# Attention with a pre-norm and a ternary second layer: reordered issue of small steps

## The edit

The five operations that make the band of the distance bias move into `emit_band`, called after the statistics of strip 7 are applied. In the first two chunks `ln_stats`, `ln_rs` and `ln_apply` are emitted ahead of more of the projections, more projections are cut into halves, and the transpose of strip 3 is evicted by ScalarE. The DMA transposes of f of chunk 0 (`ftrans`) are spread into stage 1. The loads 5 to 7 of the second layer's weight are emitted behind the DMA transposes of the rows of stage 2, and `quant` and `scale_prep` some slots later. In the second phase `ffn` and `final` go from place 7 to place 13 of a strip, and in its first strip the maxima and the sums come a few places later.

```diff
-        DVE.op(lambda e, w: e.tensor_scalar(
-            band[:, :], band[:, :], col(ROWB), -float(MAXD - 1),
-            ALU.subtract, ALU.add))
...
+        def emit_band():
+
+            DVE.op(lambda e, w: e.tensor_scalar(
+                band[:, :], band[:, :], col(ROWB), -float(MAXD - 1),
+                ALU.subtract, ALU.add))
...
+            er_free[0] = (DVE.last(),)
...
         fproj(0, 0, 0)
         xtrans(2)
         fproj(0, 1, 0)
-        xtrans(3, DVE)
+        xtrans(3)
+        ln_stats(4)
+        fproj(0, 2, 0)
         fproj(0, 0, 1)
-        fproj(0, 1, 1)
-        ln_stats(4)
-        fproj(0, 2)
         ln_rs(4)
         ln_apply(4)
         ln_stats(5)
-        fproj(0, 3)
+        fproj(0, 1, 1)
+        fproj(0, 2, 1)
         xtrans(4)
         ln_rs(5)
         ln_apply(5)
+        fproj(0, 3)
         fproj(0, 4, 0)
         xtrans(5)
+        ln_stats(6)
         fproj(0, 4, 1)
-        ln_stats(6)
-        fproj(1, 0, 0)
-        fproj(1, 1, 0)
         ln_rs(6)
         ln_apply(6)
         ln_stats(7)
+        fproj(1, 0, 0)
+        fproj(1, 1, 0)
+        xtrans(6)
         fproj(1, 2, 0)
-        fproj(1, 3, 0)
-        xtrans(6)
-        fproj(1, 4, 0)
         ln_rs(7)
         ln_apply(7)
+        emit_band()
+        fproj(1, 3, 0)
+        fproj(1, 4, 0)
+        xtrans(7)
         fproj(0, 5)
-        xtrans(7)
         fproj(0, 6)
         fproj(0, 7)
         for k in range(3):
             ln_stats(8 + k)
         fproj(1, 0, 1)
+        egroup(0, 0)
         fproj(1, 1, 1)
-        egroup(0, 0)
+        egroup(1, 0)
         fproj(1, 2, 1)
-        egroup(1, 0)
         fproj(1, 3, 1)
-        fproj(1, 4, 1)
         ln_stats(11)
         egroup(2, 0)
+        fproj(1, 4, 1)
         ftrans(0, 0)
         ftrans(0, 1)
-        fproj(1, 5)
-        ftrans(0, 2)
-        ftrans(0, 3)
         ln_rs(8, 4)
         ln_apply(8)
         ln_apply(9)
+        fproj(1, 5)
+        egroup(3, 0)
         fproj(1, 6)
-        ftrans(0, 4)
-        ftrans(0, 5)
-        egroup(3, 0)
+        ftrans(0, 2)
+        ftrans(0, 3)
         xtrans(8)
         ln_apply(10)
-        fproj(1, 7)
-        ftrans(0, 6)
-        ftrans(0, 7)
         xtrans(9)
         ln_apply(11)
+        fproj(1, 7)
...
-                    when = [0, 1, 2, 3, 6, 7, 8, 11, 13]
+                    when = [0, 1, 2, 3, 6, 7, 8, 10, 12]
...
-                    for k, i in enumerate((10, 12, 14, 15)):
+                    for k, i in enumerate((9, 11, 13, 14)):
                         at_slot(i, lambda k=k: xtrans(s0 + k))
+                    for h in range(4, NH):
+                        at_slot(h - 4, lambda h=h: ftrans(0, h))
...
-                    (2, 4, ft_load, 4), (2, 8, ft_load, 5),
-                    (2, 12, ft_load, 6), (2, 16, ft_load, 7),
+                    (2, 4, ft_load, 4), (2, 13, ft_load, 5),
+                    (2, 15, ft_load, 6), (2, 17, ft_load, 7),
...
-                    (3, 17, quant, 0), (3, 20, quant, 1), (4, 5, quant, 2),
+                    (3, 20, quant, 0), (3, 22, quant, 1), (4, 5, quant, 2),
...
-                at_slot(15, scale_prep)
+                at_slot(18, scale_prep)
...
-                at_mark(0, 7, lambda: (ffn(I + 2), final(I + 2)))
+                at_mark(0, 13, lambda: (ffn(I + 2), final(I + 2)))
             if nx >= 0:
-                at_mark(0, 26, lambda: csum(nx))
+                at_mark(*((1, 30) if first else (0, 26)), lambda: csum(nx))
             if nn >= 0:
                 if first:
-                    at_mark(0, 17, lambda: (mfin_col(nn, last_cm[0]),
+                    at_mark(0, 20, lambda: (mfin_col(nn, last_cm[0]),
                                             mfin_tmp(nn)))
-                    at_mark(0, 19, lambda: mfin_col(nn - 1, last_cm[0]))
+                    at_mark(0, 22, lambda: mfin_col(nn - 1, last_cm[0]))
                     for g, pos in zip(range(6, -1, -1),
-                                      (21, 23, 25, 27, 34, 39, 44)):
+                                      (24, 25, 27, 28, 34, 39, 44)):
                         at_mark(*divmod(pos, 32), lambda g=g: mfin4(g))
...
-                    at_mark(0, 28, lambda: mfin_row(nn))
+                    at_mark(0, 29 if first else 28, lambda: mfin_row(nn))
```

More of the change, by code:

```diff
@@ L248, in build_nc @@
         fband2 = at(R_ER, BWID, F32, "band2")
-        DVE.op(lambda e, w: e.tensor_scalar(
-            band[:, :], band[:, :], col(ROWB), -float(MAXD - 1),
-            ALU.subtract, ALU.add))
[L252 to L259, removed]
+        def emit_band():
+            DVE.op(lambda e, w: e.tensor_scalar(
+                band[:, :], band[:, :], col(ROWB), -float(MAXD - 1),
+                ALU.subtract, ALU.add))
+            DVE.op(lambda e, w: e.tensor_scalar(
+                fband2[:, :], band[:, :], -1.0, float(MAXD), ALU.mult, ALU.add))
+            DVE.op(lambda e, w: e.tensor_scalar_add(
+                band[:, :], band[:, :], float(MAXD)))
+            DVE.op(lambda e, w: e.tensor_tensor(
+                band[:, :], band[:, :], fband2[:, :], ALU.min))
+            DVE.op(lambda e, w: e.tensor_scalar(
+                band[:, :], band[:, :], 0.0, -BSCALE, ALU.max, ALU.mult))
+            er_free[0] = (DVE.last(),)
         def warm(n):
```

## The computation

```python
x = x + attn(layernorm(x), W, b)
x = x + ffn(layernorm(x), weight)

def attn(x, W, b):
    f = einsum('bsd,hd->bsh', x, W) + b
    e = einsum('bih,bjh->bij', f, f) + clip(abs(i - j), 0, 10) * 0.01
    return einsum('bij,bjh->bih', softmax(e), f)

def ffn(x, weight):
    scale = max(mean(abs(weight)), 1e-5)
    w_ternary = clip(round(weight / scale), -1, 1)
    return einsum('bsi,oi->bso', x, w_ternary * scale)
```

## The kernel as it stood

| what | value |
|---|---|
| time, three runs | 971.8, 974.35, 1026.07 us, median 974.35 us |
| profiled execution, its time | 970.58 us |
| its span on the slowest core | 968.9 us |
| TensorE busy | 938.1 us (97%) |
| VectorE busy | 566.4 us (58%) |
| ScalarE busy | 334.5 us (35%) |
| granted clock, mean of each core | 0.994 to 1.0 |

### One profiled run, no edit

The page is one execution under the profiler, slowest core; times in us unless marked ns, Lnnn a source line. Parts: engine busy times, 40 slices in busy tenths (PEclk is TensorE's granted clock), DMA queues, the critical chain, the costliest instruction groups (busy, mean ns, idle before and its releaser), DMA issues.

```text
span 968.9 us, 15189 instructions; the slowest of 8 cores (959.4 to 968.9 us)
## 1 busy us (share of the span) xinstructions
PE 938.1 (97%) x4767; PEld 456.9 (47%) x4767; DVE 566.4 (58%) x857; ACT 334.5 (35%) x471; POOL 311.6 (32%) x336
## 2 busy tenths in 40 slices
PE   7799989999999999999999999999999999999998
PEld 6464434444444444544444444444444444444443
DVE  6566688888887778432433444444454455565643
ACT  3555544333333354334342332222213213122110
POOL 4111212121222223000111233244354365575760
PEclk9999999999999999999999999999999999999999
DMA  8467698496888369796798999999999997867422
GB/s 274 162 157 213 169 280 226 146 255 173 184 218 230 117 183 236 237 264 196 211 227 214 229 223 207 227 218 227 245 200 204 228 221 194 236 174 198 147 57 76
DMA packets 230074, 195.81 MB, mean 202 GB/s; under 512 B 136910, under 2 KB 200682, under 8 KB 228074
## 3 DMA queue, kind: packets, MB, share of 16 engines
q1 hardware_dynamic: 146170, 79.99, 37.1%
q10 hardware_dynamic: 68432, 63.44, 26.8%
q0 software_dynamic: 15392, 51.40, 16.8%
HBM read 108.79 MB, written 53.49 MB: 167 GB/s over the span
## 4 chain that ended last, share of the span: by engine, by line
PE 71%; DVE 16%; DMA 8%; issue 3%; ACT 1%; DVEq 1%; SPq 0%; ACTq 0%; POOL 0%; POOLq 0%
PE pb L791 38%; PE pb L464 13%; PE pb L853 11%; DMA ln2T<-ln 6%; PE pb L400 6%; DVE rm L498 4%; DVE cmax L505 4%; PE pt L284 2%; DVE st L321 1%; DVE st L323 1%; DVE lnb L350 1%; DVE wqb L959 1%; DMA ln1Ta<-lnb 1%; DVEq L62 1%; DMA ln1Tb<-lnb 1%
## 5 line engine op out<-in xcount | busy, mean ns | idle before, releaser
L464 PE MATMUL pb<-fT 128*128 128x512 bf16 (+3 forms) x1152 | 238.1, 362 | 2.4 <-ACT fT L410 1.3
L791 PE MATMUL pb<-f,pTb 128*128 128x512 bf16 x1024 | 232.9, 380 | 0.0
L791 PE MATMUL pb<-f,pTa 128*128 128x512 bf16 x1024 | 230.2, 379 | 0.0
L464 PEld LDWEIGHTS pb<-fT 128*128 128x128 bf16 x1152 | 110.4, 98 | 121.8 <-issue 4.8
L791 PEld LDWEIGHTS pb<-f,pTa 128*128 128x128 bf16 x1024 | 99.8, 99 | 114.1
L791 PEld LDWEIGHTS pb<-f,pTb 128*128 128x128 bf16 x1024 | 99.9, 99 | 111.7
L500 POOL DMA_DIRECT2D escr<-er x128 | 70.8, 556 | 253.6 <-ACT er L490 146.7
L803 DVE SCALAR_TENSOR_TENSOR o<-pb,st,xres 128x512 f32<-128x512 f32 x64 | 48.0, 751 | 138.3 <-PE pb L791 138.3
L490 ACT COPY er<-pb 128x512 f32<-128x512 f32 (+2 forms) x128 | 70.1, 547 | 129.9 <-PE pb L464 40.5
L744 POOL TENSOR_TENSOR acc<-acc 128x128 f32<-128x128 f32 (+6 forms) x90 | 108.7, 1207 | 13.5 <-POOL acc L744 0.9
L498 DVE TENSOR_REDUCE rm<-er 128x1 f32<-128x512 f32 (+2 forms) x128 | 81.5, 637 | 22.4 <-ACT er L490 10.1
(11 more groups left out here) (107 smaller groups left out, 692.2 us busy)
## 6 DMA issues: line engine op xcount, KB each, us to landing
escr<-er POOLq DMA_DIRECT2D x105, 256.0 KB, 3.6
xres<-x POOLq DMA_DIRECT2D x32, 512.0 KB, 9.4
out<-outb SPq DMA_DIRECT2D x31, 512.0 KB, 8.0
xb<-x SPq DMA_DIRECT2D x28, 512.0 KB, 5.9
wst<-wt SPq DMA_DIRECT2D x8, 512.0 KB, 15.7
wst<-ft SPq DMA_DIRECT2D x8, 512.0 KB, 7.2
escr<-eB POOLq DMA_DIRECT2D x15, 256.0 KB, 2.4
eB<-escr ACTq DMA_DIRECT2D x2, 1920.0 KB, 13.2
```

Source lines behind the costliest of these rows:

```text
L464: inst = e.matmul(bk[:, 0:n], fT[:, h * S + I * P:h * S + (I + 1) * P], fT[:, h * S + c0:h * S + c0 + n], start=(h == 0), stop=(h == NH - 1))
L791: inst = e.matmul(bank[bav[nb]][:, :], pT[I % 2][:, j * P:(j + 1) * P], f_sb[:, j * D + nb * 512:j * D + (nb + 1) * 512], start=(pos == 0) ...
```

## Forecast, written ahead of the run

TensorE, busy 938.1 of 968.9 us, was taken as the bound, so only its idle time could be saved. Terms of 10 us less 1 to 2 us of costs left 8 to 9 us: 965.5 us, range 957 to 974.

## Timing with the edit

Run time went down by 1.1%.

The changed kernel took 962.0 us (median), the kernel before beside it 973.08 us; the ratio is 0.9891, with a 95% interval of 0.9861 to 0.992. That is 1.1% faster; the interval, times 973.08 us, gives 8 to 14 us. The times are medians over all executions; the ratios leave out slow ones, most of them with one die at a visibly lower clock. The profiled execution took 962.55 us, its slowest core 961.0 us against 968.9 us.

A forecast was written before the change was run, and what follows sets the result against it.

The forecast's parts named there:

- The bound: Whole span: TensorE is busy 938.1 of 968.9 us, so reordering can give back at most its 30.8 us idle.
- The root steps: First chunks: ScalarE's root steps go ahead of projection evictions, taking half of TensorE's 8.1 us normalized-strip waits away, 4 us.
- The band: Kernel start: five band operations hold VectorE from 3.58 to 6.11 us ahead of the first statistics; moving them saves 1.5 us.
- The second layer: Second-layer products wait 4.0 us for the transposed strip in five waits; six products more in front save 3 us.
- The feared way to the other side: Later second layer holds buffers and VectorE's queue, about 1 us in some 28 strips, near 1,000 us; over 2% slower: 0.03.
- The maxima and the scale step: Later maxima and later scale step: perhaps 1.5 us saved of waits of 1.4 and 1.0 us.
- New waits that I cannot see: Unlocated new waits, counted against the saving together with the fourth strip's eviction on ScalarE, 1 to 2 us.
- the eviction moved to ScalarE: Fourth strip's eviction, moved to ScalarE: a cost counted together with unseen new waits at 1 to 2 us.

The follow-up runs named there:

- the filled kernel: The kernel before with 14 small float32 products that nobody reads added in front of the transpose of strip 5; 969.03 us, ratio 0.9973 (0.9932 to 1.0014).

## Review

### Why the prediction was right, and where it was not

**The outcome, and its main cause.** The forecast was 965.5 us, 957 to 974, a little faster but within 2%; 962.0 us and a ratio of 0.9891 bear it out. The main cause is the start, that is the new order of the first two chunks and of the first stage behind them. (Stage c makes the scores of chunk c.) With this alone the kernel took 966.99 us (ratio 0.995, 0.9928 to 0.9972), and the span on the mean of all cores was 6.6 us shorter. With the later second layer and the later maxima added, and nothing else, it took 962.79 us (0.9916, 0.9902 to 0.9931), and with the whole change 962.0 us. In the profiled executions, the start and stages 1 and 2 account for 4.8 us of 8.3 us on the mean of the cores.

**The bound.** The prediction said that no reordering can give back more than TensorE's idle time, 30.8 us. This step was wrong, though the gain did not come near the bound. Busy time fell too, 938.1 to 933.6 us, since TensorE ran less of it at a lowered clock. Up to the last product, over the six fully recorded cores of each profiled execution, idle time fell by 4.4 us (26.0 to 21.6) and time lost to a lowered clock by 4.0 us (4.3 to 0.3); together they are about the whole 8.3 us. Over more executions the clock's share is smaller: it lost 3.5 us before (33 executions) and 1.0 us after (3), of a gain of 9.2 us. Filling one wait near 30 us with products that nobody reads left the order as it was, yet the clock stayed up there on all eight cores and stage 1 began 1.1 us earlier. The prediction named the granted clock of 0.83 in the slice from 30 to 40 us and put no term on it.

**The root steps.** Half of the 8.1 us of waits for normalized strips was to go, 4 us, because ScalarE's root steps would no longer stand behind projection evictions. On the slowest core 2.5 us went (8.1 to 5.6), on the mean of the eight cores 2.0 us (7.8 to 5.8). The mechanism is seen on one strip: the root step of strip 6 began 0.7 us after its statistics in place of 3.5 us, but TensorE's wait for it fell only from 0.80 to 0.50 us. The largest piece is another: the wait for strip 5 fell from 2.98 to 1.46 us because one projection more was put into it, while its root step began 0.15 us after its statistics both times. The prediction also laid part of this wait at 120 us; all six waits end before 45 us, and the slice from 120 to 130 us holds waits for a DMA transpose and a projection eviction. With the band left in front, the new order of the start alone made stage 2 begin 4.5 us earlier, so the order gave the 4 us, in part through the clock.

**The band.** Of the 2.5 us that the band held VectorE, 1.5 us were counted. The first statistics began 1.29 us earlier, when the input landed. Putting the band back in front cost about 1 us at stage 2, but at the end no difference shows (ratios of 0.9949 and 0.995). A fair size for the start, not shown in the time.

**The second layer.** From the 4.0 us of waits on the slowest core, 3 us were to go. The size was off because that core was not typical: the mean over the eight cores was 1.5 us. With the second layer and the maxima moved alone, no core waited for the transposed strip, the part behind the first two strips was 2.0 us shorter, and the ratio was 0.9987 (0.996 to 1.0014). Now and then the transfer is far later. With the old place one core of the filled kernel stood 13.54 us for a transposed strip:

```profile
632.67 2.72 PE L853 MATMUL pb<-wqTa,ln2T 128*128 128x512 bf16 x6 [13.54 <-DMA ln2T<-ln]
```

Six products, 216 ns apart in the trace, cover 1.3 us of such a wait and no more. Over the five runs with the old place the wait was 2.0 us for each core on the mean, over the three with the new place 0.3 us; the first has two of these late transfers in 40 cores (13.5 and 10.0 us), and that the later place spares them is not shown. The feared way to the other side, a second layer that holds every strip up by a microsecond, did not come.

**The maxima and the scale step.** These 1.5 us did not appear at the end. The first two strips of the second phase took 39.6 us, against 39.7 us: a little more idle time, and a clock that was no longer lowered. The scale step's wait, 1.6 us on the mean of the eight cores, went, but inside the part that gave its gain back.

**What was not counted.** The scale step, the two ternary steps and three weight loads were moved together, and only the scale step had a term. Stage 3 became 4.9 us shorter with the whole change, the largest gain of any stage, and stages 4 and 5 became 3.7 us longer. With these steps back in their old places the kernel took 962.79 us and had the same mean span (957.2 against 957.8 us). In the kernel before they alone gave 973.62 us, a ratio of 1.0009. "New waits that I cannot see", put at 1 to 2 us, were these 3.7 us, paid for by a gain that was not seen either; which of the three kinds of step makes the one or the other stays open. What the eviction moved to ScalarE costs, counted in the same 1 to 2 us, no run shows by itself. So the total came near for reasons that partly cancel, and in that it was luck.

### What to carry to other kernels

Where one engine waits for a strip that others prepare, put more of its own work into that wait, and put the short steps that release it ahead of evictions that wait for it in turn; count what the wait does to the clock as well, since a lowered clock behind it cost another 1.0 us at the start and 1.6 us in stage 3. A stage that grows shorter because work left it is judged only together with the stage that receives the work. And a wait, or a lowered clock, read on the slowest core of one execution is one draw: look at it on all cores and in more executions before pricing it.

### What was not expected of the hardware

The lowered clock comes on some cores and not on others for the same instructions. In three traces with the same unchanged start, the granted clock fell to its 1.2 GHz level near 32 us on 6, 7 and 2 of the 8 cores. Cores that kept 2.4 GHz had been busy 1.35 to 1.76 us between 28 and 32 us, cores that did not 1.15 to 1.75 us, so the busy time does not tell them apart; what does stays open. With the new start it did not happen there on any of the 32 cores of four runs, although TensorE still idled 1.9 of 4 us between 28 and 32 us on one of them; one core had its drop earlier, at 25.7 us. And the transposes of the second layer, at a mean wait of 1.5 us for each core, can land so late that one strip costs 13.5 us.
